# Two stacked graph attention layers on one core: four instead of three of twelve probability chunks transposed by DMA, and elementwise work dealt out anew

## The edit

MOVED goes from 3 to 4, so eight chunks of a tile are transposed by TensorE and four by DMA; the high and low parts of the four are made chunk by chunk. In the first stage ScalarE multiplies the attention sums by the reciprocal of the softmax sum as it copies them from PSUM; GpSimd does the two additions to the residual and the normalization that VectorE did. Two of the four masks of a tile are made two steps later, and the loop over tiles is one round shorter. In group 0 of the second stage the 30 values to be split are written to PSUM, and VectorE makes their low parts in GpSimd's place. The diff, cut to its core:

```diff
@@ constants and helpers @@
-MOVED = 3
+MOVED = 4
+        VALS_BANKS = (2, 3, OUT3)
+        def vals1_ps(k):
+            return ps[:, VALS_BANKS[k % len(VALS_BANKS)], 0:P]
-            for t in range(NB + 3):
+            for t in range(NB + 2):
@@ sync @@
-                    sp.wait_ge(moved_hi_set, tile + 1)
+                    sp.wait_ge(moved_hi_set, MOVED * (tile + 1))
...
-                    sp.wait_ge(moved_lo_set, tile + 1)
+                    sp.wait_ge(moved_lo_set, MOVED * (tile + 1))
@@ gpsimd, first stage @@
-            def moved_low(tile):
-                pool.wait_ge(moved_hi_set, tile + 1)
+            def moved_low(tile, i):
+                pool.wait_ge(moved_hi_set, MOVED * tile + i + 1)
...
-                nc.gpsimd.tensor_tensor(moved_lo, rows[:, tile % 2 * N:tile % 2 * N + MOVED * CHUNK], moved_hi,
-                                        ALU.subtract).then_inc(moved_lo_set, 1)
+                nc.gpsimd.tensor_tensor(moved_lo[:, i * CHUNK:(i + 1) * CHUNK], row_chunk(tile % 2, i),
+                                        moved_hi[:, i * CHUNK:(i + 1) * CHUNK], ALU.subtract).then_inc(moved_lo_set, 1)
             def tile_rstd(t, par, known):
                 ahead = t < NB - 1
+                moved = 1 <= t <= NB
                 if t < NB:
                     make_edges(t, 2)
-                if t >= 3:
-                    score_cols(t - 3)
+                if moved:
+                    moved_low(t - 1, 0)
+                    moved_low(t - 1, 1)
                 if t < NB:
                     make_edges(t, 3)
...
-                if 1 <= t <= NB:
-                    moved_low(t - 1)
+                if moved:
+                    moved_low(t - 1, 2)
+                    moved_low(t - 1, 3)
...
                 if ends_tile(known):
-                    pool.wait_ge(ve_set, t - 1)
+                    tile = t - 2
+                    pool.wait_ge(att_out, tile + 1)
+                    pool.wait_ge(xr_in[par], 16 * (t // 2))
+                    nc.gpsimd.tensor_tensor(xr[:, par, :], att[:, 0:P], xr[:, par, :], ALU.add).then_inc(u1_set, 1)
+                    pool.wait_ge(u1_set, tile + 1)
+                    nc.gpsimd.tensor_tensor(xr[:, par, :], att[:, P:2 * P], xr[:, par, :], ALU.add).then_inc(u_set, 1)
+                    pool.wait_ge(ve_set, tile + 1)
                     nc.gpsimd.tensor_tensor(small[:, 4:5], small[:, 3:4], consts[:, 0:1], ALU.pow).then_inc(rstd_set, 1)
+                    pool.wait_ge(rstd_set, tile + 1)
+                    nc.gpsimd.tensor_scalar(x1_all[:, tile, :], xr[:, par, :], moments[:, 0:1], small[:, 4:5], ALU.subtract,
+                                            ALU.mult).then_inc(x1_set, 1)
+                    score_cols(tile)
@@ gpsimd, second stage, low_part @@
-                if g == 0:
-                    pool.wait_ge(vals1_hi_set, k + 1)
-                    nc.gpsimd.tensor_tensor(vals1_lo[:, k, :], vals1[:, n, :], vals1_hi[:, k, :].bitcast(F32),
-                                            ALU.subtract).then_inc(vals1_lo_set, 1)
@@ scalar @@
-                        nc.scalar.copy(att[:], ps[:, PV, 0:2 * P]).then_inc(att_out, 1)
+                        act.wait_ge(scaled_set, t - 1)
+                        nc.scalar.activation(att[:], ps[:, PV, 0:2 * P], ACT.Copy, scale=small[:, 2:3]).then_inc(att_out, 1)
...
-                    if c == MOVED and 1 <= t <= NB:
-                        act.wait_ge(exp_set, C * (t - 1) + MOVED)
+                    if 0 <= c - LAG < MOVED and 1 <= t <= NB:
+                        i = c - LAG
+                        act.wait_ge(exp_set, C * (t - 1) + i + 1)
...
-                        nc.scalar.copy(moved_hi, rows[:, (1 - par) * N:(1 - par) * N + MOVED * CHUNK]).then_inc(moved_hi_set, 1)
+                        nc.scalar.copy(moved_hi[:, i * CHUNK:(i + 1) * CHUNK], row_chunk(1 - par, i)).then_inc(moved_hi_set, 1)
...
+                    if c == C - 1 and t == NB + 1:
+                        score_sums(t - 2)
...
+                k = splits_before(n)
+                if split_of(n):
+                    after(act, vals1_lo_set, k + 1 - len(VALS_BANKS))
+                nc.scalar.activation(vals1_ps(k) if split_of(n) else vals1[:, n, :], x1_all[:, n, :], ACT.Identity,
+                                     scale=d_col[:, n:n + 1], bias=d_col[:, n:n + 1]).then_inc(vals1_set, 1)
...
-                    nc.scalar.copy(vals1_hi[:, splits_before(n), :], vals1[:, n, :]).then_inc(vals1_hi_set, 1)
+                    nc.scalar.copy(vals1_hi[:, k, :], vals1_ps(k)).then_inc(vals1_hi_set, 1)
@@ vector @@
-                        if c in (0, 2) and scores_of(known):
-                            make_mask(t, 2 + c // 2, known)
+                        if c in (2, 4) and scores_of(known):
+                            make_mask(t, 1 + c // 2, known)
...
-                        if c == ATT_STEP + 1:
-                            dve.wait_ge(scaled_set, t - 1)
-                            dve.wait_ge(att_out, t - 1)
...
-                            nc.vector.scalar_tensor_tensor(out=xr[:, par, :], in0=att[:, 0:P], scalar=small[:, 2:3],
-                                                           in1=xr[:, par, :], op0=ALU.mult, op1=ALU.add).then_inc(u1_set, 1)
-                        if c == ATT_STEP + 1:
-                            dve.wait_ge(u1_set, t - 1)
-                            nc.vector.scalar_tensor_tensor(out=xr[:, par, :], in0=att[:, P:2 * P], scalar=small[:, 2:3],
-                                                           in1=xr[:, par, :], op0=ALU.mult, op1=ALU.add).then_inc(u_set, 1)
                         if c == ATT_STEP + 2:
                             dve.wait_ge(u_set, t - 1)
+                            after(dve, x1_set, t - 2)
...
-                    if c == 0 and t >= 3:
-                        dve.wait_ge(rstd_set, t - 2)
-                        nc.vector.tensor_scalar(x1_all[:, t - 3, :], xr[:, 1 - par, :], moments[:, 0:1], small[:, 4:5],
-                                                ALU.subtract, ALU.mult).then_inc(x1_set, 1)
...
+            def vals1_low(n):
+                k = splits_before(n)
+                dve.wait_ge(vals1_hi_set, k + 1)
+                nc.vector.tensor_tensor(vals1_lo[:, k, :], vals1_ps(k), vals1_hi[:, k, :].bitcast(F32),
+                                        ALU.subtract).then_inc(vals1_lo_set, 1)
...
                     weights(g, n)
+                    if g == 0 and split_of(n):
+                        vals1_low(n)
```

More of the change, by code:

```diff
@@ L359, in load_tile @@
                     tile = t - 2
-                    sp.wait_ge(moved_hi_set, tile + 1)
+                    sp.wait_ge(moved_hi_set, MOVED * (tile + 1))
                     if tile < 2:
-                        sp.wait_ge(vals_lo, (6, 9)[tile])
+                        sp.wait_ge(vals_lo, MOVED * (tile + 2))
                     after(sp, pv_done, C * (tile - 1))
                     sp.dma_start_transpose(movedT[:, par, 0], moved_hi).then_inc(movedT_in[par], 16)
-                    sp.wait_ge(moved_lo_set, tile + 1)
+                    sp.wait_ge(moved_lo_set, MOVED * (tile + 1))
                     sp.dma_start_transpose(movedT[:, par, 1], moved_lo).then_inc(movedT_in[par], 16)
@@ L444, in score_cols @@
                     nc.gpsimd.tensor_tensor(x1_total[:], x1_total[:], x1, ALU.add).then_inc(total_set, 1)
-            def moved_low(tile):
-                pool.wait_ge(moved_hi_set, tile + 1)
+            def moved_low(tile, i):
+                pool.wait_ge(moved_hi_set, MOVED * tile + i + 1)
                 if tile == 0:
-                    pool.wait_ge(vals_lo, 3)
+                    pool.wait_ge(vals_lo, MOVED)
                 if tile >= 1:
                     pool.wait_ge(movedT_in[(tile - 1) % 2], movedT_loads(tile - 1))
-                nc.gpsimd.tensor_tensor(moved_lo, rows[:, tile % 2 * N:tile % 2 * N + MOVED * CHUNK], moved_hi,
-                                        ALU.subtract).then_inc(moved_lo_set, 1)
+                nc.gpsimd.tensor_tensor(moved_lo[:, i * CHUNK:(i + 1) * CHUNK], row_chunk(tile % 2, i),
+                                        moved_hi[:, i * CHUNK:(i + 1) * CHUNK], ALU.subtract).then_inc(moved_lo_set, 1)
             def tile_rstd(t, par, known):
                 ahead = t < NB - 1
+                moved = 1 <= t <= NB
                 if t < NB:
                     make_edges(t, 2)
-                if t >= 3:
-                    score_cols(t - 3)
+                if moved:
+                    moved_low(t - 1, 0)
+                    moved_low(t - 1, 1)
                 if t < NB:
@@ L769, in tile_steps @@
                         nc.scalar.copy(pT_hi[:, n % PT_SLOTS, :], ps[:, PT0 + n % NPT, :]).then_inc(pT_hi_set, 1)
-                    if c == MOVED and 1 <= t <= NB:
-                        act.wait_ge(exp_set, C * (t - 1) + MOVED)
+                    if 0 <= c - LAG < MOVED and 1 <= t <= NB:
+                        i = c - LAG
```

(25 more changed lines are left out.)

## The program it belongs to

```python
def L0(x, inp, adj, weight):                  # 6144 rows, D = 128
    scores = where(adj > 0, einsum('md,de,ne->mn', x, weight, inp), -2**32 + 1)
    return softmax(scores / 0.07, axis=1) @ inp
def L1(x, adj, W, a1, a2):
    Wh = x @ W
    e = leaky_relu((Wh @ a1)[:, None] + (Wh @ a2)[None, :], 0.2)
    return elu(softmax(where(adj > 0, e, -9e15), axis=1) @ Wh)
x = layernorm(x + L0(x, inp, adj, w0))
x = layernorm(x + L1(x, adj, w1, a1, a2))
```

## Where the time went without the edit

| | before |
|---|---|
| device time, median of 3 runs | 1484.14 us (1483.11 to 1484.22) |
| the profiled execution: its own time, and its span in the profile | 1483.2 us, 1481.4 us |
| granted clock of TensorE, mean | 0.993 of full speed |
| TensorE busy | 1436.3 us (97%) |
| VectorE busy | 1315.4 us (89%) |
| ScalarE busy | 1070.4 us (72%) |
| GpSimd busy | 991.0 us (67%) |
| DMA queue 1, share of the 16 engines | 69.4% |
| chain that ended last | PE 90%, POOL 5%, issue 2%, ACT, DVE and DMA 1% each |

### Its profile

One profiled execution on the slowest core, in us unless ns is written; L12 is line 12 of the kernel. 1 busy time (PEld: TensorE's weight loads), 2 busy tenths in 40 slices (PEclk: granted clock), 3 DMA queues, 4 the chain that ended last, 5 costly groups with the idle time before them and its releaser, 6 DMA issues.

```text
span 1481.4 us, 28297 instructions
## 1 busy us (share of the span) xinstructions
PE 1436.3 (97%) x9853; PEld 1028.5 (69%) x9853; DVE 1315.4 (89%) x2291; ACT 1070.4 (72%) x2339; POOL 991.0 (67%) x648
## 2 busy tenths in 40 slices
PE   8899999999999999999999999978999999999995
PEld 4577777777777777777777777765566666666664
DVE  6899999999999999999999999958779797979794
ACT  6688888888888888888888888878745454545463
POOL 6855555555555555555555555528999999999995
PEclk9999999999999999999999999998999999999998
DMA  8898889888889998888889888663335253434420
GB/s 266 260 283 246 241 236 256 253 237 246 246 239 235 258 250 244 242 252 237 243 245 262 231 246 241 174 130 65 86 72 114 65 112 72 106 80 99 86 57 14
DMA packets 378765, 278.81 MB, mean 188 GB/s; under 512 B 307712, under 2 KB 354048, under 8 KB 378624
## 3 DMA queue, kind: packets, MB, share of 16 engines
q1 hardware_dynamic: 378624, 277.01, 69.4%
HBM read 160.56 MB, written 40.89 MB: 136 GB/s over the span
## 4 chain that ended last, share of the span: by engine, by line
PE 90%; POOL 5%; issue 2%; ACT 1%; DVE 1%; DMA 1%; SPq 0%; POOLq 0%; ACTq 0%; DVEq 0%
PE ps L580 16%; PE ps L606 13%; PE ps L666 11%; PE ps L659 10%; PE ps L582 8%; PE ps L619 8%; PE ps L618 8%; PE ps L617 8%; PE ps L643 5%; POOL p_lo L491 2%; POOL edges L421 1%; PE ps L677 1%; PE ps L550 1%; POOL vals_lo L487 1%; POOL inp_sb L411 0%
## 5 line engine op out<-in xcount | busy, mean ns | idle before, releaser
L421 POOL TENSOR_SCALAR edges<-neg_mask 128x1536 uint8<-128x1536 bf16 x192 | 287.0, 1495 | 305.5 <-DVE neg_mask L888 304.6
L782 ACT ACTIVATE rows<-rows,exp_bias 128x512 f32<-128x512 f32 x576 | 415.1, 721 | 38.6 <-DVE exp_bias L978 38.6
L491 POOL TENSOR_TENSOR p_lo<-p,p_hi 128x1024 fp32r<-128x1024 f32 x180 | 424.3, 2389 | 13.3 <-PE ps L643 7.8
L1005 DVE SCALAR_TENSOR_TENSOR p<-ps,e_col,edgesT 128x1024 f32<-128x1024 f32 x288 | 349.0, 1276 | 62.2 <-PE ps L636 37.5
L913 DVE CUSTOM_DVE_ANT_0 rows<-ps,neg_mask 128x1024 f32<-128x1024 f32 x288 | 351.0, 1219 | 31.1 <-PE ps L619 24.7
L769 ACT CAST pT_hi<-ps 128x512 f16<-128x512 f32 x432 | 251.6, 582 | 130.9 <-PE ps L606 122.7
L580 PE MATMUL ps<-vals,pT_hi 128*128 128x256 f16 x1728 | 331.4, 273 | 2.4 <-DVE pT_lo L922 1.3
L811 ACT CAST p_hi<-p 128x1024 fp32r<-128x1024 f32 x180 | 185.1, 1047 | 176.6 <-DVE p L1005 170.9
L582 PE MATMUL ps<-vals,pT_lo 128*128 128x128 f16 x1728 | 308.3, 219 | 0.0
L922 DVE TENSOR_TENSOR pT_lo<-ps,pT_hi 128x512 f16<-128x512 f32 x432 | 287.7, 683 | 17.2 <-ACT pT_hi L769 17.0
L606 PE MATMUL ps<-ident,rows 128*128 128x128 f32 x1728 | 263.2, 275 | 4.3 <-DVE pT_lo L922 2.4
(11 more groups left out here) (109 smaller groups left out, 1728.0 us busy)
## 6 DMA issues: line engine op xcount, KB each, us to landing
adj_sb<-adj SPq DMA_DIRECT2D x192, 768.0 KB, 5.4
edge_rows<-edges SPq DMA_DIRECT2D x192, 192.0 KB, 4.9
xq<-x SPq DMA_DIRECT2D x48, 64.0 KB, 2.6
xr<-x SPq DMA_DIRECT2D x48, 64.0 KB, 1.9
out<-y_w SPq DMA_DIRECT2D x5, 512.0 KB, 3.6
inp_sb<-inp SPq DMA_DIRECT2D x3, 768.0 KB, 8.4
inp_sb<-inp_sb SPq DMA_TRANSPOSE x96, 4.7
edgesT<-edge_rows SPq DMA_TRANSPOSE x48, 5.3
```

The lines of the kernel that those rows point to most:

```text
L491: nc.gpsimd.tensor_tensor(p1_lo[:, m % LO_SLOTS, :], p1[:, (NB * g + n) % P_SLOTS, :], p1_hi[:, m % HI_SLOTS, :].bitcast(F32), ALU.subtrac ...
L782: nc.scalar.activation(row_chunk(1 - par, c), row_chunk(1 - par, c), ACT.Exp, bias=exp_bias[:, 1 - par:2 - par], scale=EXP_SCALE, accum_ou ...
L1005: nc.vector.scalar_tensor_tensor(out=p1[:, (NB * g + n) % P_SLOTS, :], in0=ps[:, R_ROW:R_ROW + 2, :].rearrange("p b w -> p (b w)"), scalar ...
```

## A guess before measuring

The prediction took TensorE to bound the first stage and GpSimd group 0 of the second. Its terms summed as 1484 - 21 - 9 + 3 = 1457 us, with 1447 to 1469 us in 8 of 10 cases.

## Measured

The kernel now needs 1.7% less time.

| | before | after |
|---|---|---|
| device time, median | 1484.12 us (1483.11 to 1484.22) | 1457.82 us (1457.51 to 1458.37) |
| ratio | | 0.9826, 95% interval 0.9813 to 0.9839 |
| span of the profiled execution | 1481.4 us | 1456.6 us |
| period of a tile in the first stage | 19.90 us | 19.35 us |
| start of the last scores | 970.6 us | 948.8 us |

The period is the distance between two transposes of `x` on TensorE; row terms are the transposes that `spread_r` puts into PSUM. The differences of the last four rows add up to that of the span: -21.8 + 3.7 - 6.7 + 0 = -24.8 us. The medians are 26.3 us apart; the other 1.5 us is the difference between these two profiled executions (1483.2 and 1458.37 us) and the medians, and no stage is shown to have it.

What follows compares the result with a forecast made beforehand.

Steps and rivals of the forecast that it cites:

- A tile gets shorter by what TensorE sheds, 0.44 us, 21 us in all: First stage: TensorE, never pausing, sheds one chunk's four transposes, 0.44 us a tile, 21 us over 48 tiles.
- If nobody else becomes the limit: First stage: condition on TensorE's gain; by busy time, neither ScalarE nor GpSimd reaches the 19.6 us of a tile.
- GpSimd gains 2 to 3 us a tile: First stage: GpSimd takes on some 2 to 3 us of work a tile, out of 9 us idle.
- ScalarE, forecast 0.2 us up: First stage: ScalarE gains an estimated 0.2 us of work a tile and does not become the limit.
- Group 0 of the second stage ends near 73 us instead of 82, 9 us saved: Second stage, group 0: without low parts GpSimd needs 72 us, VectorE about 73; the group saves 9 us.
- 3 us lost around the end of the first stage: End of first stage: last tile waits for longer DMA transposes and its normalization runs on slower GpSimd; 3 us lost.
- The DMA may become the limit, 1518 us: First stage, rival: longer DMA transposes add 3.1 us, a tile takes 20.9 us, the kernel 1518 us; given little chance.

## Afterwards

### Why the prediction came out right, and where it was off

**The outcome.** The change takes the kernel from 1484.12 to 1457.82 us; 1457 had been forecast. The main cause is that TensorE, which has no pause in the first stage, transposes one chunk of 512 probabilities less in each of 48 tiles of rows: a tile went from 19.90 to 19.35 us, and the last scores start 21.8 us sooner. The second cause is group 0 of the second stage, 6.7 us shorter. At the end of the first stage 3.7 us are lost.

**"A tile gets shorter by what TensorE sheds, 0.44 us, 21 us in all": right, and shown.** With one chunk of the changed kernel transposed twice, the extra four transposes took 0.44 us at their place and the tile 0.69 us more (1487.37 us). The tile fell by 0.55 us, more than the 0.44: before, one step in each tile was 1.86 us where its neighbours were 1.75, TensorE's transpose there starting 0.15 us after VectorE had finished the low part two chunks back; after, no such step is left. This is not owed to the work taken from VectorE: with the fourth chunk and the cut into pieces alone the tile fell by 0.53 us. Over 43 steady tiles 0.55 us make 24 us. The start gave back 2.2 us (its second, third and fourth periods went from 9.46, 24.03 and 21.41 to 9.07, 26.01 and 22.06 us), one late tile of 20.04 us another 0.7, and the last tile gained 1.0. That the 21 us of the forecast came out is in part luck: the larger gain per tile and the longer start were both not foreseen, and they nearly cancel.

**"If nobody else becomes the limit", judged by busy time: the weak step.** It came out right for this kernel, but the argument did not carry it. With the fourth chunk given to the DMA and nothing else changed, the same argument gives the same gain; that kernel took 1547.87 us, 64 us more than before, with VectorE busy 190.74 of 200 us, GpSimd 109.53 and TensorE 184.31. What decides is which operations meet. A mask of VectorE (SBUF to SBUF) that starts while GpSimd has an operation under way stands until that one is over: it ended 0.81 to 0.83 us after GpSimd's in the traces of all eight kernels, unless it began within some 0.1 us of either end of that operation. So it took 1.47 us in the kernel before, 1.56 after, and 1.72, 2.23 or 3.43 in three others, in place of 0.95; the two shortest fit into the slack of their tiles, the others cost TensorE time. VectorE works in order, and TensorE then waits for the low part behind the mask. This agrees with the Trainium skill, "SBUF — State Buffer", section "Who interferes with whom": VectorE (in an operation in a mode of two ports, or with two inputs in SBUF against a GpSimd operation that reads SBUF) and GpSimd each hold the ports they share for a whole instruction, and the other blocks.

**What of the rearrangement the fourth chunk needs: shown.** The cut of GpSimd's subtraction of 2048 columns (4.08 us) and of ScalarE's copy before it into four pieces each, and nothing else, brings the tile from 21.29 to 19.37 us and the kernel to 1467.35 us. That is 9.5 us more than the whole change (6.3 in the spans of the two profiled executions); the low parts of the values in group 0 account for 6.4 of them, and the rest is hardly clear of noise. Freeing VectorE of the residual and the normalization is not needed for it. With the masks at their later steps, but the residual left on VectorE and GpSimd's products for the second stage left in their old place, the kernel took 1530.47 us. TensorE lost time twice in a tile there: 0.66 us where the residual's addition met GpSimd's edge bytes (1.52 us in place of 0.35), and 0.85 us where ScalarE stood 1.49 us for those products and everything behind it came late. So the later masks and the moves that go with them are together worth 0.02 us in the steady tile, and the later masks without the moves lose. What each move is worth alone beside the later masks was not run; the split is read from the trace. The changed kernel with three chunks took 1515.15 us, with a mask of 2.23 us in its tile: the parts fit each other as they stand, and the chunk's price can't be had by taking it away alone. Whether the residual's move is worth something with the masks at their old steps was not tried.

**"GpSimd gains 2 to 3 us a tile": mis-sized.** It gained 5.2 (10.7 to 15.9 us): the four pieces take 1475 ns in the mean, waits for VectorE within, 5.9 us against 3.1 for the one operation of before; the two additions 0.9, the normalization 0.80 where VectorE took 0.34, and the edge bytes 1.62 each against 1.50. It stayed under 19.35 us and cost nothing in the steady tile. ScalarE, forecast 0.2 us up, stayed the same.

**"Group 0 of the second stage ends near 73 us instead of 82, 9 us saved": right about GpSimd, wrong about what sets the group afterwards.** It took 81.4 us before and 74.7 after. With the low parts of the values back on GpSimd it took 81.4 us again and the kernel 1464.23. The forecast made VectorE the next limit, with 73 us of work (61 for the weights, 9 for the low parts, and 3 for the mean's steps that no row gives). VectorE was busy 64.3 us and had its last weights done 6.1 us before the group's end. TensorE came to set it: after the first weights, from 987.9 us on, it was busy 69.8 of 70.2 us. The five other groups, which have no values to split, take 75.2 us each in both kernels with TensorE busy all the time, so hardly more than the 6.7 us was there to gain.

**"3 us lost around the end of the first stage": right in size.** It was 3.7 us: the way from the last scores to the last transpose is 2.18 us longer, that from there to the end of the last chunk fed by DMA 0.66 us, and that from there to group 0's row terms, with the normalization on GpSimd, 0.87 us.

**"The DMA may become the limit, 1518 us": it did not.** The fear was that the two transposes of a tile, a third larger, add 3.1 us of load. The DMA share rose from 0.89 to 0.93, per tile from 17.7 to 18.0 us; that price was far too high, and each transpose still lands in 4.7 us. With the chunk and the pieces alone the share was 0.98, and the tile 19.37 us.

### What to carry to other kernels

Work shed by a saturated TensorE came off the time in full here, but only where the other engines' operations did not meet in a bad place; with the long subtraction left whole, 64 us were lost instead. So read the duration of the same operation in each step of the period (smallest against largest), not its mean or the engine's busy share. Where VectorE works from SBUF to SBUF in order and a saturated engine waits behind it, cut long operations of GpSimd into pieces; that cut, with ScalarE's copy cut likewise, was worth 80 us here. And when one part of a change moves steps, the parts cannot be priced alone: here the change without its fourth chunk took 1515 us and the change without its moves of work between VectorE, GpSimd and ScalarE (of which the values' low parts are worth 6 us) 1530, both more than the 1484 with no part of it.

### What was not expected of the hardware

A VectorE mask of 1536 elements takes 0.95 us, but with GpSimd under way it ends 0.81 to 0.83 us after GpSimd's operation, whatever the length of that one: it took 1.16 us where it met an addition of 0.45 us and 3.43 us beside a subtraction of 4.08 us. In the same stretches VectorE's operations that read PSUM ran beside GpSimd at their usual length (masked scores 1.23 us, the low part of a chunk 0.69 us). GpSimd is held up in turn: three pieces of 1.16 us took 4.18 us with one mask in between.

The DMA engines showed a share of 0.98 over 200 us with no engine waiting for them in the tile, so in this kernel a share near one was not a limit.
